# Two-block sequence kernel: last q, k, v projection one step sooner, four raw up chunks inside the attention steps, one gelu over all four

### Which function is being tuned?

```python
# x: (16, 128, 128), c: (16, 128)
mod = silu(c) @ ada_w.T + ada_b
shift_msa, scale_msa, gate_msa, shift_mlp, scale_mlp, gate_mlp = split(mod, 6, axis=1)
h = layernorm(x) * (1 + scale_msa) + shift_msa
q, k, v = split_heads(h @ qkv_w.T + qkv_b)            # 16 heads of 8
attn = softmax(where(mask, q @ k.T * 8 ** -0.5, -1e9))
x = x + gate_msa * ((attn @ v) @ proj_w.T + proj_b)
h = layernorm(x) * (1 + scale_mlp) + shift_mlp
h = gelu_tanh(h @ fc1_w.T + fc1_b) @ fc2_w.T + fc2_b  # 128 -> 512 -> 128
x = x + gate_mlp * h
```

### What does the change do?

The q, k and v of the last group go from steps 8, 9, 10 to 7, 8, 9 (step 7 therefore turns sequences 14 and 15 both). The transposes of MLP group 0 go from step 11 to 10, raw chunks 0, 1, 2 to steps 11, 12, 13, and chunk 3 to step 15. All four chunks are raw, and one gelu of 128x2048 takes the place of one of 128x512 from PSUM and one of 128x1536. VectorE's normalisation for MLP group 0 (`d_norm(0)`), done in two halves in steps 9 and 10 ahead of the copy of the transposed maxima, is done whole in step 9 and behind that copy; that of group 1, in step 13, goes behind the copy as well.

```diff
--- before.py
+++ after.py
@@ -156,7 +156,13 @@
             return PER_GROUP * (G * k + g + 1)
 
         UP = (2, 0, 1, 3)
-        RAW = 3
+        RAW = 4
+
+        def ahead(b):
+            return (b + 1) // G + 1 if b >= 7 else b // G + 1
+
+        def phase(b):
+            return (b + 1) % G if b >= 7 else b % G
 
         K_BANK = (7, 6, 6, 6)
         V_BANK = (4, 6, 6, 6)
@@ -209,10 +215,10 @@
             spread_k(0)
             for b in range(B):
                 shift(b)
-                if b + G < B and b % G == 0:
-                    spread_q(b // G + 1)
-                if b == 2 or G < b < B - G and b % G == 1:
-                    spread_k(b // G + 1)
+                if b in (0, 4, 7):
+                    spread_q(ahead(b))
+                if b in (2, 5, 8):
+                    spread_k(ahead(b))
             for n, (b, size) in enumerate(((0, G), (G, G), (2 * G, G), (3 * G, 2), (3 * G + 2, 1), (3 * G + 3, 1))):
                 sp.wait_ge(s["d_res"], n + 1)
                 sp.dma_start(out[:, b:b + size], xs[:, b:b + size]).then_inc(s["y_out"], 16)
@@ -285,15 +291,13 @@
                         pe.wait_ge(s[p + "h"], g + 1)
                     if p == "b_" and g:
                         pe.wait_ge(s["b_gelu"], FC * (g - 1) + chunks.index(f) + 1)
-                    if p == "d_" and g == 1 and f == RAW:
-                        pe.wait_ge(s["d_g0"], 1)
                     if p == "d_" and g > 1:
                         pe.wait_ge(s["d_gelu"], FC * (g - 2) + chunks.index(f) + 1)
                     mm(ps[:, h_bank + f, :], w(w1, C, C * f), hT[g % 2][:], start=True, stop=True).then_inc(s[p + "M1"], 1)
 
             def m_down(p, g, w2, o_bank, js=range(G)):
                 if p == "d_":
-                    pe.wait_ge(s["d_gelu"], FC * g) if g else pe.wait_ge(s["d_g0"], 2)
+                    pe.wait_ge(s["d_gelu"], FC * g) if g else pe.wait_ge(s["d_g0"], 1)
                 else:
                     pe.wait_ge(s["b_gelu"], FC * (g + 1))
                 if p == "b_" and 0 < g < 3:
@@ -400,7 +404,7 @@
                 scores(b)
                 weighted(b - 2)
                 back_b(b - 3)
-                if b + LEAD < B:
+                if b < 8:
 
                     if b % G == 1:
                         pe.wait_ge(s["c_q"], b // G + 2)
@@ -411,16 +415,18 @@
                     elif b == G:
                         pe.wait_ge(s["c_v"], 2)
                     turn_x(b + LEAD)
+                    if b == 7:
+                        turn_x(b + LEAD + 1)
                 back_c(b - 4)
                 scores_t(b - 1)
                 back_a(b - 2)
                 turn_maxima(b)
-                if b % G < 3 and b // G + 1 < B // G:
-                    g = b // G + 1
-                    pe.wait_ge(s["c_h"], min(b + LEAD + 1, B))
-                    if b % G == 0:
+                if phase(b) < 3 and ahead(b) < B // G:
+                    g = ahead(b)
+                    pe.wait_ge(s["c_h"], min(b + LEAD + 1, B) if b != 7 else B)
+                    if phase(b) == 0:
                         project_q(g)
-                    elif b % G == 1:
+                    elif phase(b) == 1:
                         pe.wait_ge(s["c_q"], g + 1)
                         project_k(g)
                     else:
@@ -550,23 +556,22 @@
 
             for b in range(G, B):
                 step(b)
-                if b == B - 5:
+                if b == B - 6:
                     pe.wait_ge(s["c_v"], B // G)
                     m_norm("d_", 0, 6)
-                if b == B - 4:
+                if b == B - 5:
                     pe.wait_ge(s["d_h"], 1)
                     raw_up(0)
-                if b == B - 3:
-                    pe.wait_ge(s["d_raw"], 1)
-                    raw_up(1)
+                if b in (B - 4, B - 3):
+                    pe.wait_ge(s["d_raw"], b - (B - 5))
+                    raw_up(b - (B - 5))
                 if b == B - 2:
-                    pe.wait_ge(s["d_raw"], 2)
+                    pe.wait_ge(s["d_raw"], 3)
                     m_norm("d_", 1, 6)
                 if b == B - 1:
                     pe.wait_ge(s["d_h"], 2)
-                    raw_up(2)
+                    raw_up(3)
             pe.wait_ge(s["c_max"], 2 * B)
-            mm(ps[:, RAW, :], w("fc1", C, C * RAW), hT[0][:], start=True, stop=True).then_inc(s["d_M1"], 1)
             back_b(B - 3)
             back_c(B - 4)
             weighted(B - 2)
@@ -579,7 +584,7 @@
             back_b(B - 2)
             weighted(B - 1)
             back_c(B - 2)
-            pe.wait_ge(s["d_raw"], 3)
+            pe.wait_ge(s["d_raw"], RAW)
             m_norm("d_", 2, 6)
             back_a(B - 1)
             m_up("d_", 1, "fc1", 0, UP, slice(3, 4))
@@ -715,14 +720,14 @@
             def step(b):
                 if 0 <= b - 2:
                     weights_of(b - 2, 1)
-                if b == 3 or b > 3 and b % G == 2 and b // G + 1 < B // G:
-                    front_k(b // G + 1)
-                elif b == 4 or b > 4 and b % G == 3 and b // G + 1 < B // G:
-                    front_v(b // G + (1 if b > 4 else 0))
-                if b in (B - 4, B - 1):
-                    affine("d_", (b - (B - 4)) // 3, 3, bank(6), (0, 1, 2))
-                if b in (B - 3, B - 2):
-                    raw(b - (B - 3))
+                if b in (3, 6, 9):
+                    front_k(b // 3)
+                elif b in (4, 7, 10):
+                    front_v((b - 1) // 3)
+                if b in (B - 5, B - 1):
+                    affine("d_", (b - (B - 5)) // 4, 3, bank(6), (0, 1, 2))
+                if B - 4 <= b < B - 1:
+                    raw(b - (B - 4))
                 if 0 <= b - 2 < B:
                     back_o(b - 2)
                 if 0 <= b - 3:
@@ -731,10 +736,12 @@
                     projected(b - 4)
                 if b == 2:
                     front_h(LEAD + 1)
-                if b > 1 and b + LEAD < B:
+                if 1 < b < 8:
                     front_h(b + LEAD)
-                if b in (B - 4, B - 1):
-                    affine("d_", (b - (B - 4)) // 3, 3, bank(6), (3,))
+                if b == 7:
+                    front_h(b + LEAD + 1)
+                if b in (B - 5, B - 1):
+                    affine("d_", (b - (B - 5)) // 4, 3, bank(6), (3,))
                 if 0 <= b - 1 < B:
                     weights_of(b - 1, 0)
 
@@ -764,15 +771,13 @@
             weights_of(B - 2, 1)
             projected(B - 4)
             turned_o(B - 3)
-            raw(2)
+            raw(3)
             projected(B - 3)
             weights_of(B - 1, 0)
             weights_of(B - 1, 1)
             a(spare[:], spare[:], gelu)
-            act.wait_ge(s["d_M1"], FC)
-            a(hid[0][:, RAW], bank(RAW), gelu, bias=col("cols1", COL1["fc1"] + RAW)).then_inc(s["d_g0"], 1)
             act.wait_ge(s["d_raw"], RAW)
-            a(hid[0][:, 0:RAW], hid[0][:, 0:RAW], gelu).then_inc(s["d_g0"], 1)
+            a(hid[0][:], hid[0][:], gelu).then_inc(s["d_g0"], 1)
             d_gelus(1)
             affine("d_", 2, 3, bank(6))
             d_gelus(2)
@@ -999,14 +1004,14 @@
 
             def step(b):
                 maxima(b)
-                if b in (9, 10):
-                    d_norm(0, (0, 1) if b == 9 else (2, 3))
+                turned_max(b)
+                if b == 9:
+                    d_norm(0)
                 if b == B - 3:
                     d_norm(1)
-                turned_max(b)
                 normalise(b - 2)
-                if b % G == 0 and b // G + 1 < B // G:
-                    front_q(b // G + 1)
+                if b in (4, 7):
+                    front_q(ahead(b))
                 if 0 <= b - 5:
                     next_statistics(b - 5)
```

### Where does the old version spend its time?

The page is one execution under the profiler, slowest core; times in us unless marked ns, Lnnn a source line. Parts: engine busy times, 40 slices in busy tenths (PEclk is TensorE's granted clock), DMA queues, the critical chain, the costliest instruction groups (busy, mean ns, idle before and its releaser), DMA issues.

```text
span 183.5 us, 5666 instructions
## 1 busy us (share of the span) xinstructions
PE 175.1 (95%) x2250; PEld 135.1 (74%) x2250; DVE 122.0 (66%) x372; ACT 110.7 (60%) x229; POOL 100.7 (55%) x187
## 2 busy tenths in 40 slices
PE   6999999899999999999999989999999999999994
PEld 6986777678476698878768866787677755768593
DVE  6789869859315269585776777887788855562334
ACT  6425876793982830577656665676755877956500
POOL 8929999969850205934546642975087466470000
PEclk9999999999999999999999999999999999999999
DMA  4992000211900300101011001010000000001103
GB/s 112 401 413 112 4 0 14 63 24 43 389 25 0 120 0 5 59 5 59 4 62 63 5 2 62 7 63 4 5 5 5 2 5 0 4 0 57 61 0 114
DMA packets 4277, 10.91 MB, mean 59 GB/s; under 512 B 540, under 2 KB 1260, under 8 KB 3948
## 3 DMA queue, kind: packets, MB, share of 16 engines
q1 hardware_dynamic: 3788, 8.83, 13.5%
q10 hardware_dynamic: 464, 1.73, 2.5%
HBM read 7.24 MB, written 1.09 MB: 45 GB/s over the span
## 4 chain that ended last, share of the span: by engine, by line
PE 82%; POOL 11%; ACT 2%; issue 2%; DVE 1%; POOLq 0%; DVEq 0%
PE ps L305 16%; PE ps L292 13%; PE ps L359 10%; PE ps L340 10%; PE ps L376 9%; PE ps L433 4%; POOL xn L1105 3%; POOL xb L1091 3%; PE ps L386 3%; POOL rstd L1086 2%; PE ps L230 2%; PE ps L317 2%; PE ps L324 2%; PE ps L396 2%; PE ps L391 2%; PE ps L320 2%
## 5 line engine op out<-in xcount | busy, mean ns | idle before, releaser
L974 DVE TENSOR_REDUCE nm<-ps 128x8 f32<-128x1024 f32 x32 | 37.7, 1219 | 8.7 <-PE ps L340 8.7
L696 ACT ACTIVATE shared<-ps 128x1024 f32<-128x1024 f32 x32 | 31.0, 1021 | 16.5 <-PE ps L359 16.5
L1086 POOL TENSOR_TENSOR rstd<-var_eps,half 128x4 f32<-128x4 f32 x16 | 16.3, 1020 | 37.3 <-DVE var_eps L818 19.3
L305 PEld LDWEIGHTS ps<-W,hid 128*128 128x128 f32 x256 | 29.6, 192 | 1.7 <-issue 1.4
L305 PE MATMUL ps<-W,hid 128*128 128x128 f32 x256 | 30.3, 276 | 0.0
L292 PE MATMUL ps<-hT,W 128*128 128x512 f32 x56 | 25.9, 596 | 0.0
L663 ACT ACTIVATE hid<-ps,W 128x512 f32<-128x512 f32 x28 | 18.2, 693 | 6.7 <-PE ps L292 6.7
L340 PEld LDWEIGHTS ps<-k_pad,q_pad 32*128 32x128 f32 x512 | 15.8, 186 | 8.3 <-issue 7.8
L622 ACT ACTIVATE hT<-ps,shift,scale 128x128 f32<-128x128 f32 x44 | 16.9, 466 | 7.8 <-PE ps L230 7.8
L359 PE MATMUL ps<-q_pad,k_pad 32*128 32x128 f32 x512 | 18.8, 282 | 1.5 <-ACT oT L707 0.5
L340 PE MATMUL ps<-k_pad,q_pad 32*128 32x128 f32 x512 | 18.8, 283 | 1.4 <-ACT shared L696 1.4
(11 more groups left out here) (132 smaller groups left out, 324.9 us busy)
## 6 DMA issues: line engine op xcount, KB each, us to landing
gate<-gates SPq DMA_DIRECT2D x1, 2048.0 KB, 7.0
xs<-x SPq DMA_DIRECT2D x4, 256.0 KB, 5.7
gate<-mask ACTq DMA_DIRECT2D x1, 1024.0 KB, 10.3
q_pad<-apT SPq DMA_DIRECT2D x4, 256.0 KB, 2.4
k_pad<-apT SPq DMA_DIRECT2D x4, 256.0 KB, 2.4
W<-weights SPq DMA_DIRECT2D x1, 768.0 KB, 11.7
out<-xs SPq DMA_DIRECT2D x3, 256.0 KB, 2.3
W<-weights SPq DMA_DIRECT2D x1, 512.0 KB, 8.0
```

Of the source, the lines that this page charges most:

```text
L305: ins = mm(bank(o_bank)[:, j], hid[g % 2][:, f, j], w(w2, C, C * f), start=(f == 0), stop=(f == FC - 1), skip_group_check=True)
L696: a(pT[b % 2][:, 2 * e:2 * e + 2], ps[:, 4 * e:4 * e + 2, :].rearrange("n r (t q) -> n r t q", t=4), ACT.Exp, scale=HD ** -0.5).then_inc(s ...
L974: v.tensor_reduce(nm[b % 2][:, 8 * e:8 * e + 8], ps[:, 2 * e:2 * e + 2, :].rearrange("n r (t k) -> n (r t) k", t=4), AX.X, ALU.max, negate ...
L1086: p.tensor_tensor(rstd[:, k, G * g:G * g + G], var_eps[:, k, G * g:G * g + G], half[:, 0:G], ALU.pow)\
```

### How long did it take before?

| | |
|---|---|
| median of 3 runs | 185.45 us (184.04 to 185.47) |
| profiled execution, time / span | 185.37 us / 183.5 us |
| busy share TensorE / VectorE / ScalarE / GpSimd | 95% / 66% / 60% / 55% |
| granted TensorE clock | 1.0 in the whole span |
| chain that ended last, TensorE's share | 82% |
| scores to scores, steps with a group's work: step 5 / 13 | 5.22 us (91.12 to 96.34) / 5.22 us (132.87 to 138.09) |
| scores to scores, step 7, without a group's work | 5.10 us (101.60 to 106.70) |
| VectorE idle ahead of line 980, 85 to 160 us | 8.7 us in 10 waits, 0.9 us at most |

### Did it help?

New time over old: 1.0123, so slower.

Over 9 runs each the changed kernel takes 186.63 us (186.04 to 187.28) and the kernel before 184.32 us (183.96 to 185.47). The ratio is 1.0123, with a 95% interval from 1.0099 to 1.0147: 2.3 us slower. The kernel before had been shown with a median of 185.45 us of 3 runs; the runs of either kernel differ among themselves by over 1 us, and the profiled executions differ even ahead of the changed part. The first scores of second attention start at 63.31 us in the profiled execution of before and at 62.25 us in that of after, and nothing ahead of them was changed. So the two traces are best compared from there: counted so, the changed kernel is 1.97 us longer (119.85 against 117.88 us).

What follows compares the result with a forecast made beforehand. TensorE was taken to bound the changed stretch, nearly without idle time. One more full step +0.1, the end -0.4 and late maxima +0.8 us summed to +0.5 us: 185.8 us expected, range 184.4 to 186.8 us.

Steps and rivals of the forecast that it cites:

- The rival: Second attention: moved projections, transposes and chunks make the loss, with one light step less; posed for the experiments, no chance given.
- The chain: Steps 10 and 14: normalisation behind the copy delays maxima about 0.7 us against 0.36 us slack, +0.8 us in all.
- The term that failed: VectorE's normalisation for the MLP: four sequences were taken to need 1.25 us.
- The light step does not absorb the wait: Step 10: scores wait through the exponential, so the about 0.35 to 0.5 us lost there is not absorbed.
- One more full step costs 0.1 us: Light steps 7, 11 and 14 become only 10 and 14; light takes 5.11 us, full 5.22 us: +0.1 us.
- 0.4 us won at the end: Chunk 3, 0.86 us, leaves the end; weighted values still need exponentials, so about 0.4 us is won.
- The single gelu: Between the last exponential and first down matmuls, with about 0.9 us to spare: wins nothing.
- The strongest way to slower: Late maxima delay the chain twice per place, step 7's two turned sequences hold up its exponential: 2.3 us more, 187.8 us.

### Why was the prediction right on the mechanism and wrong on its size?

**The main cause.** The changed kernel takes 186.63 us against 184.32 us, because the change put VectorE's normalisation of four sequences for the MLP behind the copy of the transposed maxima, in steps 9 and 13 of second attention (a step serves one sequence). There it pushes back the next maxima, TensorE's transposed scores wait for their first half, and an exponential and the next scores wait in turn. The kernel before with only the normalisations made whole and put there takes 186.42 us, and its trace is 2.07 us longer from the first scores on (119.95 - 117.88); the changed kernel's is 1.97 us longer. The changed kernel with the normalisations whole, but ahead of the copy, takes 184.28 us, and is 0.14 us shorter than before by the same count (117.74 - 117.88). The rival, that the moved TensorE work costs the time, falls with both runs. The medians differ by 2.3 us and the traces by 1.97 us; the 0.3 us between them was not followed up.

**The chain was foreseen, its size was not.** The prediction had the maxima late by 0.7 us against a slack of 0.36 us, the time that lay between the first half of the maxima and the transposed scores, so 0.35 to 0.5 us lost in each of the two places, 0.8 us in all. Against the changed kernel with the normalisations ahead of the copy, the scores of step 11 come 0.97 us later (60.28 - 59.31) and those of step 15 2.11 us later (82.26 - 80.15), so the two places cost 0.97 and 1.14 us. The term that failed is the length of the normalisation: it was put at 1.25 us, from a group of four at 154.08 us in the kernel before, where GpSimd is at work beside the first two operations and idle beside the last two. In steps 9 and 13 GpSimd works with gaps of under 0.1 us, and the four hold the chain for 2.01 us. With GpSimd's operations there cut to one column they took 1.02 us, and the kernel 184.44 us, with the normalisation still behind the copy; the two places then cost 0.10 and 0.15 us by the same count (59.41 - 59.31, and 0.25 us up to step 15). So nearly all of the loss needs both, the place behind the copy and GpSimd's work beside it. The late maxima began 1.48 us later than before (56.56 - 55.08 us after the first scores), and 1.48 less the slack of 0.36 us is 1.1 us, near what each place lost. So the sum's form holds, and the length was short by 0.8 us in each place (2.08 against 1.25 us by the timeline).

A row of the kernel before told about half of this. The same four operations in its own step 13, with GpSimd busy, took 1.68 us:

```profile
136.31 1.68 DVE L827 TENSOR_SCALAR xn<-xs,mean,rstd 128x128 f32<-128x128 f32 x4
```

The rest, from 1.68 to 2.08 us, was not traced to a cause. Beside a busy GpSimd a single one of the operations took from 337 to 618 ns in the kernel before, and 541 to 608 ns behind the copy in the changed one, so where they fall between GpSimd's operations may decide it; this is not shown.

**The light step does not absorb the wait: right.** Step 10, "light" as no group's work is at its end, has only four transposes there, and TensorE waits for an exponential ahead of the next scores. The stall lies ahead of the transposed scores, on which that exponential depends, so it reaches the next scores in full. TensorE's idle time ahead of the transposed scores grew from 0.11 to 1.22 us, and the scores of step 11 came 0.97 us later than without the stall.

**One more full step costs 0.1 us: more than that, 0.26 us.** With the normalisations ahead of the copy the scores of step 15 come 0.26 us later than before (80.15 - 79.89), 0.15 us of it up to step 11 and 0.11 us behind it. A step without a group's work is limited by the exponential and is hardly shorter than a full one (5.11 against 5.22 us in the kernel before). Leaving step 10 light saved nothing visible: it took 5.24 us, and 5.25 us in the kernel before, where it is full.

**0.4 us won at the end: right.** Step 15 to the end is 37.59 us against 37.99 us. The last raw chunk, 0.86 us, leaves the stretch behind the last scores, and the weighted values then wait for the exponentials, so half of it comes back. The single gelu of 128x2048, 1.90 us in place of 0.67 and 1.47 us, is nowhere on the chain. The three terms as measured, 0.26 - 0.40 + 2.11 us, give the 1.97 us by which the trace grew; the forecast sum was 0.5 us.

**The range and the chances.** That 186.63 us lies inside the range of 184.4 to 186.8 us is partly luck. The range was built on the three runs shown, which gave 185.45 us, while nine give 184.32 us; this base was 1.1 us too high and made up for most of the 1.5 us that the sum was short of. Against 184.32 us the forecast of 185.8 us was itself 0.8% slower. Within 1% had a chance of 0.92 and slower by over 1% one of 0.05, and the ratio is 1.0123. The strongest way to slower was named as late maxima that delay the chain twice in each place, with two sequences turned in step 7 that hold up an exponential, 2.3 us in all. The medians differ by just that, but not in that way: it was one delay in each place, of over twice the forecast size. The two sequences turned in step 7 held up no exponential that TensorE waited for: in the changed kernel steps 7 and 8 together took 10.52 us, against 10.40 us before, with TensorE alone on the chain.

### What carries over to other kernels?

Before an operation is moved within an engine's order, find the idle time that it filled: ahead of the copy the normalisation used 0.9 us in which VectorE waited anyway, and behind it that wait stayed empty. The two orders differed by 2.1 us over two steps in a kernel that TensorE bounds. Take an operation's length from a row where the same neighbours are at work: one operation of VectorE's normalisation had a median of 326 ns with GpSimd nearly still and of 574 ns beside a busy GpSimd. Even such a row gives a range and not one length, 1.68 to 2.08 us for the same four operations. Where runs of one kernel differ by as much as the change, count the traces from the last event ahead of what was changed.

### What did the runs show of the hardware?

VectorE's float32 operation with two per-partition scalars, 128x128 from SBUF to SBUF, takes 324 to 329 ns with GpSimd nearly still and 541 to 608 ns beside GpSimd's two-input operations in steps 9 and 13 of the changed kernel. In the kernel before the same operation took 334 or 335 ns with GpSimd idle and 337 to 618 ns with it busy, so a busy GpSimd does not lengthen every one. The most that it grew by, 0.28 us (618 - 334 ns), is near the 0.26 us by which GpSimd's operation of 128 columns (0.45 us) exceeds the one of a single column (0.19 us); that GpSimd's work on its columns is what VectorE waits for is an estimate from these rows, not shown. GpSimd's operations that overlap it in step 9 took 0.51 and 0.54 us in two cases and 0.45 to 0.46 us in the others. VectorE's maxima, which read PSUM, were not lengthened: in the kernel before each half took 1.21 to 1.23 us from 92 to 146 us, GpSimd busy or not. The Trainium skill, page "SBUF — State Buffer", section "Who interferes with whom", says that VectorE and GpSimd contend for one pair of SBUF ports, that a scalar operation of VectorE, as this one, can take the pair for its whole length, and that a reduction on this chip never does. The durations here agree with it; that one engine is locked out whole, instruction by instruction, no run here shows by itself.

The executions of one kernel differ by up to 1.7 us (183.84 to 185.5 us with GpSimd cut down). Each kernel has one profiled execution, and these differ ahead of the first scores of second attention, where all kernels are the same: the scores began at 62.14 to 62.52 us in the executions of 184.29, 184.31, 186.27 and 186.63 us, and at 63.31 and 63.57 us in those of 185.37 and 185.49 us. What decides it was not looked into.
